# Another row order for a store to HBM, and another division of the first expert's scaling

### What does this kernel compute?

```python
# layer 1 attention
q = (x @ Wq.T).reshape(b, s, h, d); k = ...; v = ...
attn = jnp.einsum('bqhd,bkhd->bhqk', q, k) * scale * dist_w
out = jnp.einsum('bhqk,bkhd->bqhd', jax.nn.softmax(attn, axis=-1), v)
...
# layer 1 experts
scores = jax.nn.softmax(xt @ wg, axis=-1)
top_scores, sel = jax.lax.top_k(scores.T, CAPACITY)          # 8 x 512
routed = xt[token_idx] * top_scores.reshape(-1, 1)
h = jax.nn.silu(jnp.einsum('ecd,edh->ech', routed, w1)) * jnp.einsum('ecd,edh->ech', routed, w3)
out = jnp.zeros_like(xt).at[token_idx].add(jnp.einsum('ech,ehd->ecd', h, w2))
```

### What was edited?

The stores' destination is walked as 64 rows of (d, h), and within each the two places of a pair, instead of the two places outside and 64 rows inside; the weights' columns are permuted on the host to suit, so that what lies in HBM is the same. The first expert's `ys` is made by ScalarE, a tile at a time, and GpSimd makes the others once the first two comparisons are done. ScalarE loads the table of Silu behind the first two copies. `UNITS` moves the products one round sooner: one in round 1, four in round 2.

```diff
-UNITS = ((0, 0, 0), (0, 0, 0), (0, 1, 1), (1, 2, 2), (1, 2, 2), (1, 2, 2), (1, 2, 2), (1, 2, 2))
+UNITS = ((0, 0, 0), (0, 0, 1), (0, 2, 2), (1, 2, 2), (1, 2, 2), (1, 2, 2), (1, 2, 2), (1, 2, 2))
...
-                        sp.dma_start(parts_dram[b, w, :, n if w == 0 else 2 - n].rearrange("a d h n -> a (d h) n"),
+                        sp.dma_start(parts_dram[b, w, :, n if w == 0 else 2 - n].rearrange("a d h n -> (d h) a n"),
                                      part[:, w, n, b * S:(b + 1) * S]).then_inc(parts_stored[b][n], 16)
...
-                pe.wait_ge(s["ys_ready"], e + 1)
+                if e == 0:
+                    pe.wait_ge(s["ys0_ready"], b + 1)
+                else:
+                    pe.wait_ge(s["ys_ready"], e)
...
+            act.wait_ge(s["s_ready"], 1)
+            for b in range(B):
+                for t in range(TB * b, TB * b + TB):
+                    last = act.activation(ys[:, 0, t, :], y[:, t, :], ACT.Identity, scale=sc8[:, t, 0:1])
+                last.then_inc(s["ys0_ready"], 1)
             for b in range(B):
                 copy_ysT(0, b)
+            act.activation(smx[:, 0:1], cst("eps"), ACT.Silu)
...
             pool.wait_ge(s["s_ready"], 1)
-            for e in range(NE):
+            pool.wait_ge(s["ge_ready"], 2)
+            for e in range(1, NE):
...
-        return w.reshape(D, HP, 2, DH8).transpose(0, 2, 3, 1).reshape(D, D)
+        return w.reshape(D, HP, 2, DH8).transpose(0, 3, 1, 2).reshape(D, D)
```

More of the change, by code:

```diff
@@ L268, in build @@
             "len_ready cs_psum zeros_ready hit_ready cnt_psum cnt_read csq_ready cstd_ready upd_ready dep_psum dep_ready wing_ready onehot_ready e_psum "
-            "x4_ready lg_psum lgm_ready lge_ready s_ready ge_ready cnt8_psum "
+            "x4_ready lg_psum lgm_ready lge_ready s_ready ge_ready cnt8_psum ys0_ready "
             "eq_ready rank_psum smask_ready ys_ready ysT_psum ysT_ready ab_psum silu_ready h_ready "
```

### Where does the old version spend its time?

How to read it: one execution, slowest core, us unless ns; L and a number is a source line. 1 busy time by engine, 2 the same in 40 slices (tenths; PEclk the granted TensorE clock), 3 DMA queues, 4 the chain that set the end, 5 groups by cost and what they waited for, 6 DMA issues and landing times.

```text
span 431.4 us, 6685 instructions
## 1 busy us (share of the span) xinstructions
PE 350.3 (81%) x2333; PEld 214.1 (50%) x2333; DVE 327.6 (76%) x915; ACT 187.2 (43%) x339; POOL 125.0 (29%) x85
## 2 busy tenths in 40 slices
PE   8979877871526503999999999999758799999996
PEld 3433454650113301666666665665545354554996
DVE  4998874878688764999999999995962665655665
ACT  4687535651521601556555565564123243443000
POOL 5500003320000113666766667660023123100000
PEclk9999977996555855899999999999555899999999
DMA  8100000000000153494000000000000000000001
GB/s 245 61 2 2 0 2 1 2 2 0 0 0 1 53 102 96 112 258 115 2 1 2 2 3 2 2 1 2 0 2 0 1 1 2 0 2 0 2 2 49
DMA packets 10768, 12.12 MB, mean 28 GB/s; under 512 B 1412, under 2 KB 9583, under 8 KB 10351
## 3 DMA queue, kind: packets, MB, share of 16 engines
q1 hardware_dynamic: 10079, 10.68, 9.1%
q0 software_dynamic: 224, 0.79, 0.9%
q10 hardware_dynamic: 432, 0.23, 0.2%
HBM read 9.59 MB, written 2.10 MB: 27 GB/s over the span
## 4 chain that ended last, share of the span: by engine, by line
PE 61%; DVE 21%; DMA 5%; ACT 5%; issue 3%; POOL 3%; SPq 0%; DVEq 0%; POOLq 0%; ACTq 0%
PE psum L735 14%; PE psum L635 12%; PE psum L748 7%; PE psum L649 6%; PE psum L625 4%; DMA qk_parts<-arena 3%; POOL ring L1045 2%; PE psum L399 2%; PE psum L717 2%; PE psum L356 2%; PE psum L410 2%; PE psum L429 2%; DVE ring L1375 2%; PE psum L596 1%; DVE y L1084 1%
## 5 line engine op out<-in xcount | busy, mean ns | idle before, releaser
L965 ACT ACTIVATE big<-psum 128x512 f32<-128x512 f32 x128 | 70.3, 595 | 72.2 <-PE psum L635 71.6
L1045 POOL TENSOR_SCALAR ring<-ring,tmax 128x512 f32<-128x512 f32 x48 | 83.2, 1736 | 47.1 <-DVE tmax L1375 47.0
L1375 DVE CUSTOM_DVE_ANT_0 ring<-psum,const 128x512 f32<-128x512 f32 x128 | 86.2, 683 | 12.8 <-PE psum L625 12.8
L635 PE MATMUL psum<-const,ring 128*128 128x128 f32 x512 | 73.1, 285 | 1.9 <-POOL ring L1045 1.5
L635 PEld LDWEIGHTS psum<-const,ring 128*128 128x128 f32 x512 | 56.0, 143 | 20.1 <-issue 15.2
L735 PE MATMUL psum<-big,arena 128*128 128x512 f32 x128 | 62.0, 625 | 0.3 <-DVE big L1429 0.3
L1381 DVE TENSOR_SCALAR ring<-ring,tmax 128x512 f32<-128x512 f32 x80 | 40.1, 501 | 0.0
L625 PE MATMUL psum<-big 48*128 48x512 bf16 x128 | 25.9, 404 | 15.5 <-DMA big<-qk_parts 14.5
L994 ACT ACTIVATE sg<-psum 128x512 f32<-128x512 f32 x32 | 19.1, 597 | 42.7 <-PE psum L735 41.6
L735 PEld LDWEIGHTS psum<-big,arena 128*128 128x128 f32 x128 | 24.3, 202 | 23.6 <-issue 23.5
L1051 POOL TENSOR_TENSOR big<-y,sc 128x1024 f32<-128x1024 f32 x8 | 16.2, 2030 | 65.4 <-PE psum L717 36.6
(11 more groups left out here) (239 smaller groups left out, 546.7 us busy)
## 6 DMA issues: line engine op xcount, KB each, us to landing
arena<-in_w SPq DMA_DIRECT2D x2, 1024.0 KB, 11.4
qk_parts<-arena SPq DMA_DIRECT2D x12, 128.0 KB
big<-qk_parts SPq DMA_DIRECT2D x6, 192.0 KB
big<-qk_parts SPq DMA_DIRECT2D x6, 128.0 KB
x<-in_x SPq DMA_DIRECT2D x2, 256.0 KB, 3.5
out_x<-x SPq DMA_DIRECT2D x2, 256.0 KB, 2.3
const<-in_const SPq DMA_DIRECT2D x1, 486.5 KB
wqkv<-in_wqkv SPq DMA_DIRECT2D x2, 192.0 KB, 4.0
```

Source lines behind the costliest of these rows:

```text
L635: last = pe.transpose(bank[4 + i % 2][:, k * P:(k + 1) * P], tw[:, i % 8, k * P:(k + 1) * P], ident)
L965: act.activation(pT[:, pair % 2, i % 2, :, (j // 2) * P:(j // 2 + 1) * P], bank[4 + i % 2].rearrange("p (k n) -> p k n", k=4), ACT.Exp).th ...
L1045: pool.tensor_scalar(tw[:, i % 8, :], tw[:, i % 8, :], tmax[:, i % 8:i % 8 + 1], None, ALU.subtract).then_inc(s["shifted_pool"], 1)
L1375: dve.tensor_tensor_reduce(out=tw[:, i % 8, :], in0=bank[i % 4], in1=cst("dist")[:, at:at + S], scale=1.0, scalar=-3.0e38, op0=ALU.mult, o ...
```

### How fast was the old version?

| | |
|---|---|
| median of 3 runs | 431.2 us (430.79 to 432.49) |
| profiled execution: own time / span | 433.18 / 431.4 us |
| busy: TensorE / VectorE / ScalarE / GpSimd | 81% / 76% / 43% / 29% |
| granted TensorE clock, mean over the span | 0.869 of full |
| chain of waits: TensorE / VectorE / DMA | 61% / 21% / 5% of the span |
| DMA over 147 to 154 / 154 to 161 us | 0.22 / 0.61 of 16 engines busy, 70 / 113 GB/s |
| TensorE busy over 154 to 161 / 347 to 360 us | 0.00 of 7.00 / 13.00 of 13.00 us |

### What happened to the run time?

Change in run time: -2.8%.

The kernel changed takes 419.6 us (median of 4 runs, 418.78 to 420.52) against 431.4 us (median of 4 runs too): ratio 0.972, 95% interval 0.970 to 0.975, so 11.8 us less. Its profiled execution took 419.49 us and has a span of 417.6 us, against 433.18 and 431.4 us before. The two spans lie 13.8 us apart, 2 us more than the medians. 0.8 us of that arose ahead of the change: the last parts of batch 0 are begun at 141.34 us here and at 142.14 before.

The account below looks back on a forecast made before the run. The prediction took the query and key parts' round trip through HBM to bound the first stretch, the search being the second; 431.2 - 9.3 (stores) - 1.5 (scaling) - 0.5 (units) = 419.9, forecast as 420.0 us, range 417.3 to 425.0.

Parts of the forecast that it names:

- The stores: Query and key parts to HBM: with 64 rows outside, stores spread over more DMA engines and land by about 151.5 us.
- the scaling: Search: GpSimd starts behind the first two comparisons, ScalarE scales the first expert; up to 1.7 us sooner, perhaps 0.2 back.
- the loads stay as they are: Before the attention's first scores: loads, like the restart's slow clock and the attention rounds, were to stay unchanged.
- the limit left behind the stores: Before VectorE's first maximum: VectorE's own work, ending at 158.29 us, becomes the limit; 9.3 us is expected gain and ceiling.
- the term of the units: Search, round 2: a unit moved ahead of the count fills part of TensorE's wait; estimated 0.5 us.
- the case against the gain in my forecast: Row order doesn't set store speed: 2.2 us each, start 167.6, new unit cancels GpSimd's saving, 431 us; within 0.5%: 0.03.
- that costs nothing, as forecast: Search, round 0: GpSimd holds up the thresholds, which aren't urgent, as TensorE's next count stands behind three units.

Follow-up runs that it names:

- the whole search part: The kernel changed with the store's row order and the host's permutation put back: 428.8 us against 430.7 for the kernel before, ratio 0.995.

### Why was the prediction right, and where its steps were not?

I forecast 420.0 us from 431.2; the kernel took 419.6 from 431.4. The stores and the scaling worked as forecast. The step that the loads stay as they are failed, the limit left behind the stores was not VectorE's own work, the term of the units was mis-sized, and part of the sum's closeness is luck.

**The main cause is the stores, as forecast.** The main cause of the 11.8 us is that each store of the query and key parts now has 64 rows outermost instead of two. The attention's first scores waited for six 128 KB stores of bf16 parts to HBM and for the loads behind them. Walked with two rows outside, the stores kept 0.14 of 16 DMA engines busy at 47 GB/s and took 2.2 us of the queue each (the transfer itself is longer, 2.8 us by our estimate, 128 KB at 47 GB/s, where the case against the gain in my forecast had them drain at 2.2 each); with 64 rows outside, six of them pass in 3.76 us, 0.63 each, and the last of batch 0 lands 12.7 us sooner. With that part alone the kernel took 423.2 us against 430.7, 7.5 of the 11.8 us (interval 4.4 to 10.8). With the row order left as it was and each store issued as two of 64 rows, the kernel took 423.9 us and DMA rose to 0.47 of 16 at 122 GB/s, with two loads of 64 KB in that window, so the size of the outermost dimension is what counts and the order of rows in HBM or SBUF is not. The Trainium skill (DMA: Bandwidth & Descriptors, Why a DMA increments its semaphore by 16 and not by 1) states that the engines used are the largest number up to 16 that divides both patterns' slowest dimension. By that rule an outer 2 gives two engines of 16, 0.125, and the trace's 0.14 agrees.

**The step that VectorE's own work would become the limit, giving 9.3 us and no more, was nearly right in its number and wrong in its reason.** I forecast that the stores would land early enough for VectorE's preparations of the cross-attention to end last. VectorE's first maximum came 9.5 us sooner; 0.8 us of that are from an earlier start of the parts in this execution and 0.35 from two products of TensorE at a higher clock, so 8.4 to 8.7 are the change's. VectorE still waited 0.94 us for the loads, and 0.4 to 1.2 us in the three other kernels with the reordered store: the two chains are nearly tied, with the loads the later one.

**The step that failed is that the loads stay as they are.** From the last store's landing to the first score was 6.15 us before (166.98 - 160.83) and 9.35 after (157.47 - 148.12); over seven profiles it is 5.9 to 6.2 us in the three with slow stores and 9.0 to 9.4 in the four with the reordered ones. Two errors cancelled: the stores landed 12.7 us sooner where I asked for 9.3, and the loads gave back 3.2 of it. I then took batch 1's stores, issued just then, for what slows the loads. With those held until the loads were done, the leg still took 9.2 us and the kernel 419.8 us. The loads are slow without any store beside them. Part of it is that more of their bytes are still under way when the last store lands: 0.97 MB moved in that leg, against 0.79 MB before, which is 1.4 of the 3 us by our estimate. The rest is open: DMA was busy 0.59 of 16 over the leg at 107 GB/s, so it was not full.

**Moving the first expert's scaling off GpSimd: forecast 1.5 us, measured 1.7 in the trace.** My 1.5 was 1.7 less 0.2 for ScalarE's eight scalings, and these cost nothing there, as the turns behind them wait for TensorE's counts. VectorE's first two comparisons took 3.01 us beside GpSimd's multiplication and 1.29 without it, and the first unit of w1 and w3 products came 1.7 us sooner behind the scores. In the four kernels with this part that unit starts 4.5 us behind the start of the first comparison, in the four without it 6.2. GpSimd's next multiplication now stretches a threshold step from 0.57 us to 0.86, and that costs nothing, as forecast: TensorE's next count starts 9 us later. The Trainium skill (SBUF — State Buffer, SBUF: two separate sides) calls the pair of ports that VectorE and GpSimd share an exclusive lock; the trace's 3.01 against 1.29 agrees with it. By two medians, 423.2 us with the store alone and 421.7 with this added, it is worth 1.4 us, but their runs overlap (420.2 to 424.5 and 420.6 to 422.8), and no run has it alone.

**Moving the units one round sooner: forecast 0.5 us, mis-sized.** Taking this back from the kernel changed cost 2.1 us (421.7 against 419.6, four runs each, not side by side, that don't overlap), and adding it alone to the kernel before gained 1.5 us (429.9 against 431.4, an interval of 0.1 to 2.7). Filling TensorE's wait behind the count of round 1 is worth 0.7 to 1.0 us in profiles in which the clock stays up. What I missed is the clock. With the old table TensorE has no products for 3.0 us behind that count and only counts for 0.8 to 1.0 us of them; with the new one it waits 1.8 us. In two profiles of four the granted clock over the 5 us from there was 0.73 and 0.77, partly at the lower of the two levels, 1.2 of 2.4 GHz, so that eight products took 5.0 to 5.2 us instead of 3.7. With the new table it stayed at 1.00 in all four, but so it did in the two others with the old one, whose waits were the same: what decides whether it falls is open. In the kernel before, eight products took 5.20 us right behind that wait, and I had taken TensorE there as simply full.

**The sum.** The parts measured separately, 7.5 for the store and 1.9 for the whole search part, make 9.4 us against 11.8 together; with both intervals that wide (4.4 to 10.8, 0.8 to 3.7), this shows no interaction, nor excludes one of 2 us. By the traces the parts are 8.4 to 8.7 us for the stores, 1.7 for the scaling and 0.7 to 1.0 for the units, 10.8 to 11.4, with 1.3 to 1.5 more where the clock would have fallen. That the forecast of 11.3 lies so near is in part luck: the stores' gain was below the 9.3 forecast, and the units' was above its 0.5.

### What carries over to other kernels?

Look at the DMA share of a stretch in which only one kind of transfer runs: a share near 2/16 with the queue blocked for microseconds by each small store is a reason to look at its outermost dimension. Reordering the store, or cutting it in two, so that 64 rows lie outside was here worth 7 us of 431, more than both changes to the engines' work together. When a slow transfer is made fast, the next one in the chain meets other traffic: budget its leg anew, since loads that had time between slow stores lose it. Here that leg grew from 6.2 to 9.4 us. A short wait of TensorE in an otherwise full stretch is priced with the clock that may fall behind it, which shows as the same products at 5.0 us instead of 3.7 in some executions only.

### What did the runs show of the hardware?

- A store of 128 x 512 bf16 from 128 partitions with two rows outermost ran on about two DMA engines (0.14 of 16, 47 GB/s), and held SyncE's queue 2.2 us; with 64 rows outermost 0.63 us.
- Twelve loads of 64 to 192 KB, issued within some 7 us and with no store beside the last of them, kept DMA 0.77 of 16 busy at 128 GB/s over 3 us and 0.59 at 107 GB/s over the leg behind the last store. That leg took 9.0 to 9.4 us, against 5.9 to 6.2 where the first eight loads had some 14 us ahead of it.
- The same 3 us without products, with 0.8 to 1.0 us of counting in them, were followed by a fall of the granted clock (0.73 and 0.77 over 5 us) in two profiles of four and by none in the other two; a fall cost the next eight products 1.3 to 1.5 us.
- GpSimd's multiplication of 128 x 1024 took 1.91 us alone, and two of them 4.73 while VectorE compared beside them; VectorE's two comparisons took 1.29 us alone and 3.01 beside GpSimd.
